# Normalized rows of tiles 10 to 15 transposed by DMA instead of TensorE, and later loads of Wq and Wk

**Profile.** The page is one execution under the profiler, slowest core; times in us unless marked ns, Lnnn a source line. Parts: engine busy times, 40 slices in busy tenths (PEclk is TensorE's granted clock), DMA queues, the critical chain, the costliest instruction groups (busy, mean ns, idle before and its releaser), DMA issues.

```text
span 353.9 us, 5613 instructions; the slowest of 8 cores (350.1 to 353.9 us)
## 1 busy us (share of the span) xinstructions
PE 336.5 (95%) x1818; PEld 165.5 (47%) x1818; DVE 204.5 (58%) x372; ACT 110.7 (31%) x211; POOL 83.2 (24%) x48
## 2 busy tenths in 40 slices
PE   6799799999999999999999999999999999999684
PEld 6654345554444444444444444444445544444241
DVE  1517567750253333331345478787877878787874
ACT  1325233342000000031266243443453444343630
POOL 8100000001000000000022055353455525345552
PEclk9999989999999999999999999999999999999899
DMA  5999999930700000052044146756777674657134
GB/s 127 201 212 209 250 231 244 227 93 2 237 0 1 2 0 2 0 122 62 0 115 99 31 111 162 147 143 162 119 154 190 169 154 138 113 142 178 31 120 178
DMA packets 44668, 43.16 MB, mean 122 GB/s; under 512 B 34016, under 2 KB 34016, under 8 KB 44640
## 3 DMA queue, kind: packets, MB, share of 16 engines
q1 hardware_dynamic: 40336, 34.41, 37.7%
q0 software_dynamic: 4304, 8.39, 14.1%
HBM read 31.52 MB, written 8.39 MB: 113 GB/s over the span
## 4 chain that ended last, share of the span: by engine, by line
PE 82%; DMA 10%; DVE 4%; issue 3%; POOL 1%; ACT 0%; DVEq 0%; ACTq 0%; SPq 0%; POOLq 0%
PE psF L334 24%; PE psF L408 17%; PE psF L424 16%; PE psBF L437 13%; PE psBF L391 8%; DMA wv_sb<-wv 7%; PE psF L352 3%; DMA xbuf<-x 3%; PE psBF L318 1%; DVE st L593 1%; DVE xq L549 1%; POOL wv_sb L275 1%; DVE st L569 1%; DVE st L485 0%; ACT A_sb L699 0%
## 5 line engine op out<-in xcount | busy, mean ns | idle before, releaser
L293 POOL TENSOR_TENSOR x1b<-x,bb_sb 128x1024 f32<-128x1024 f32 x15 | 35.3, 2352 | 164.6 <-DVE x L561 164.6
L408 PE MATMUL psF<-xnT,QT 128*128 128x512 bf16 (+3 forms) x320 | 61.4, 347 | 0.0
L424 PE MATMUL psF<-Vt,AT_sb 128*128 128x512 bf16 x272 | 61.2, 379 | 0.0
L437 PE MATMUL psBF<-wqt_sb,xqT 128*128 128x512 bf16 x240 | 55.7, 386 | 2.7 <-DVE t L586 2.7
L334 PE MATMUL psF<-wv_sb,xnT 128*128 128x512 bf16 x208 | 48.5, 389 | 0.0
L709 ACT ACTIVATE A_sb<-psF,st 128x1024 bf16<-128x1024 f32 (+7 forms) x24 | 20.5, 859 | 84.4 <-DVE st L530 79.0
L408 PEld LDWEIGHTS psF<-xnT,QT 128*128 128x128 bf16 x320 | 30.3, 98 | 30.5
L424 PEld LDWEIGHTS psF<-Vt,AT_sb 128*128 128x128 bf16 x272 | 26.0, 98 | 29.6 <-issue 0.4
L437 PEld LDWEIGHTS psBF<-wqt_sb,xqT 128*128 128x128 bf16 x240 | 23.7, 99 | 31.9 <-issue 4.8
L300 POOL TENSOR_TENSOR outf<-t,x1b 128x1024 f32<-128x1024 f32 x13 | 30.6, 2351 | 16.3 <-DVE t L586 16.3
L561 DVE SCALAR_TENSOR_TENSOR x<-psF,st,xr 128x512 f32<-128x512 f32 x32 | 23.3, 748 | 18.1 <-PE psF L424 17.8
(11 more groups left out here) (61 smaller groups left out, 298.8 us busy)
## 6 DMA issues: line engine op xcount, KB each, us to landing
xbuf<-x SPq DMA_DIRECT2D x16, 512.0 KB, 13.0
xr<-x SPq DMA_DIRECT2D x16, 512.0 KB, 4.7
y<-outf SPq DMA_DIRECT2D x15, 512.0 KB, 3.5
wv_sb<-wv POOLq DMA_DIRECT2D x4, 512.0 KB, 17.5
wqT_sb<-wqT POOLq DMA_DIRECT2D x4, 512.0 KB, 45.7
wkT_sb<-wkT POOLq DMA_DIRECT2D x4, 512.0 KB, 51.2
wqt_sb<-wqt POOLq DMA_DIRECT2D x1, 2048.0 KB, 9.8
wsb_sb<-wsb SPq DMA_DIRECT2D x1, 512.0 KB, 18.7
```

What stands on the lines that cost most here:

```text
L293: g.tensor_add(x1b_of(h)[:], x1[h % 2][:], bb[:]).then_inc(sem["s_x1b"], 1)
L408: ins = te.matmul(psS[k][:, b:b + n], QT[:, kc * S + ti * 128: kc * S + (ti + 1) * 128], xnT[:, c0:c0 + n], start=(kc == 0), stop=(kc == K ...
L424: ins = te.matmul(psMM[:, sl * 512:(sl + 1) * 512], AT_sb[h % 2][:, jj, :], Vt[:, jj * D + sl * 512: jj * D + (sl + 1) * 512], start=(jj = ...
L437: ins = te.matmul(psFF[:, sl * 512:(sl + 1) * 512], xqT_of(j)[:, kc, :], wqt[:, kc * D + sl * 512: kc * D + (sl + 1) * 512], start=(kc == ...
```

**Timings so far.**

| what | value |
|---|---|
| time, median of 3 runs (lowest to highest) | 353.88 us (352.6 to 354.07) |
| the profiled execution: time; span of its slowest core, 0 | 355.48 us; 353.9 us |
| TensorE / VectorE / ScalarE / GpSimd busy in the span | 95% / 58% / 31% / 24% |
| TensorE's longest wait for normalized rows (ends at 41.86 us) | 2.5 us |
| last issue of a row load (tile 15) | 53.7 us |
| values end, Wm begins | 86.16 us |
| share of the 16 DMA engines busy, 0 to 73 us / 80 to 90 us | nearly all / 0.05 |

**Reference program.**

```python
x = L0_attn_x                                   # (8, 2048, 1024) float32
n = layernorm(x)
K, Q, V = n @ Wk, n @ Wq, n @ Wv
scores = einsum('bnd,bmd->bnm', Q, K) / sqrt(1024), causal
x = x + softmax(scores) @ V
n2 = layernorm(x)                               # then an int8 product by rows
s = max(abs(n2), -1) / 127
x = x + round(n2 / s) @ weight_q.T * s * weight_scale + bias
```

**Modification.** The rows of tiles 10 to 15 are transposed by DMA from `xnbuf` straight into `xnT`, issued by SyncE when they are normalized and after all row loads; TensorE's transposes and VectorE's copies of these tiles fall away. TensorE and VectorE wait for the DMA's semaphores instead. GpSimd issues the loads of Wq and Wk only when tile 5's rows have landed. SyncE issues the loads of the mask, the scales and the bias only when the last pair of Wk has landed.

```diff
+NTD = NT - NX                                   # 10
@@ SyncE
+            def transpose_rows(t):
+                sy.dma_start_transpose(
+                    xnT[:].rearrange("p (c s) -> p c s", s=S)[:, :, t * 128:(t + 1) * 128],
+                    xnbuf[t % 3][:]).then_inc(sem[f"d_xT{t % 3}"], 16)
...
+            for t in range(NTD, NT):
+                sy.wait_ge(sem["s_xn"], t + 1)
+                transpose_rows(t)
+
+            sy.wait_ge(sem["d_wk3"], 16)
             sy.dma_start(mask[:], mask_h).then_inc(sem["d_mask"], 16)
             sy.dma_start(wsb[:], wsb_h).then_inc(sem["d_wsb"], 16)
             sy.dma_start(bb[:], bb_h).then_inc(sem["d_bb"], 16)
@@ GpSimd
+            wait_x(g, NX - 1)
             for p in range(4):
                 load_pair(wqTs, wqT_h, p, f"d_wq{p}")
                 load_pair(wkTs, wkT_h, p, f"d_wk{p}")
@@ TensorE
-                if t + 1 < NT:
+                if t + 1 < NTD:
                     transposes(t + 1)
-                te.wait_ge(sem["s_xnT"], t + 1 - NT0)
+                if t < NTD:
+                    te.wait_ge(sem["s_xnT"], t + 1 - NT0)
+                else:
+                    te.wait_ge(sem[f"d_xT{t % 3}"], 16 * n_xT(t))
@@ VectorE
-                wait(v, "s_trx", t - 2)
+                if t - 3 < NTD:
+                    wait(v, "s_trx", t - 2)
+                else:
+                    v.wait_ge(sem[f"d_xT{t % 3}"], 16 * n_xT(t - 3))
...
-                if t > NT0:
+                if NT0 < t <= NTD:
                     copy_out(t - 1)
                 normalize(t)
-            copy_out(NT - 1)
```

More of the change, by code:

```diff
@@ L41 @@
     "d_wk0", "d_wk1", "d_wk2", "d_wk3",
-    "d_x0", "d_x1", "d_x2", "d_x3", "d_x4", "d_x5",
+    "d_xT0", "d_xT1", "d_xT2", "d_x0", "d_x1", "d_x2", "d_x3", "d_x4", "d_x5",
     "d_xr0", "d_xr1", "d_y0", "d_y1", "d_AT0", "d_AT1", "d_xqT0", "d_xqT1",
@@ L216, in wait_x, with n_xT @@
             eng.wait_ge(sem[f"d_x{t % NX}"], 16 * (t // NX + 1))
+        def n_xT(t):
+            return len(range(t, NTD - 1, -3))
         def sync_program(sy):
+            def transpose_rows(t):
+                sy.dma_start_transpose(
+                    xnT[:].rearrange("p (c s) -> p c s", s=S)[:, :, t * 128:(t + 1) * 128],
+                    xnbuf[t % 3][:]).then_inc(sem[f"d_xT{t % 3}"], 16)
             sy.dma_start(ident[:], ident_h).then_inc(sem["d_ident"], 16)
```

**Effect.** Change in run time: +3.8%.

The changed kernel takes 366.81 us (median of 4 runs, 366.47 to 368.01) against 353.38 us beside it: ratio 1.038, 95% interval 1.0349 to 1.041. It is 13.4 us slower; 358.5 us was forecast. The profiled executions took 366.67 us (span 365.1) after and 355.48 us (span 353.9) before. The latter lies 2.1 us above its kernel's median, so the two traces show 11.2 us of the 13.4.

A forecast was written before the change was run, and what follows sets the result against it. TensorE was taken to bound the kernel from 42 to 86 us, with DMA full until about 73. Savings of 6.9 us, outweighed by tile 10's late transpose and a lower clock, put the values' end at 91.4 against 86.2: 358.5 us, range 348 to 367.

The forecast's parts named there:

- the 2.5 us wait and the slow groups: TensorE at tile 6: rows some 4 us earlier remove its 2.5 us wait and slow groups, 5.14 against 3.45 us.
- six tiles' transposes leave TensorE: On TensorE's path, six tiles' transposes come off: 6 x 0.45 = 2.7 us.
- tile 10's transpose first stands behind the row loads of its own queue: On the shared queue, it follows the loads of tiles 14 and 15, whose last rows land at 63.8 us.
- the later stages keep their length: After the values, the later stages were to take as long as before.
- 58.6 was forecast: On TensorE, the time in us at which tile 10's groups could start, given the savings.
- 6.9 forecast: On TensorE, transposes removed plus earlier tile 6 rows: together 6.9 us, values ending at 79.3 instead of 86.2 us.
- the term for the transpose beside the weights: Tile 10's DMA transpose: 3.1 us on a half-empty DMA, twice that or less among weights, landing about 69 us.
- its worse case: On the DMA engines, small packets starve until Wk has landed at about 76 us: about 366 us; no separate chance.
- The term that was too small: On TensorE after standing still some 10 us: about 1.7 us lost to a lower clock, as at 42 us.
- The forecast had 5.2 us here: At the end of the values: 91.4 against 86.2 us, which the prediction gave as 5 us more.

**Why the prediction had the direction right and the size wrong.**

**Main cause.** The changed kernel is 13.4 us slower because tile 10's transpose by DMA, on which TensorE's next groups wait, takes 21.3 us from issue to landing, and TensorE stands still for 16.4 us. The DMA engines serve the queue of the transposes and the queue of Wq and Wk one packet each in turn. From 60 to 70 us they moved 832 and 833 packets, but a transpose is 1056 packets under 512 bytes and a weight packet is about 2 KB, so the weights had 95.8% of the engines' time. With the weights loaded only after the last transpose, every transpose landed in 3.0 to 3.3 us and TensorE waited for none of them; that kernel took 368.59 us, since TensorE then waited 14.0 us for the weights. With the weights' packets cut in half, and nothing else changed, tile 10's transpose landed in 14.5 us and TensorE waited 9.6 us for it. The Trainium skill, page "DMA: Bandwidth & Descriptors", section "Queues, rings and completion order", says that each DMA engine goes round the queues packet by packet; the equal counts, 832 and 833, and 1380 and 1379 with half packets, agree with it.

**What was right.** The direction; that tile 6's rows would land earlier and remove the 2.5 us wait and the slow groups; that six tiles' transposes leave TensorE; that tile 10's transpose first stands behind the row loads of its own queue; and that the later stages keep their length. TensorE was ready for tile 10's groups at 73.63 - 16.41 = 57.22 us, where 58.6 was forecast. Before, it began them at 63.65 us, so 6.4 us were gained up to there, and the remaining tiles save 86.16 - 63.65 - 20.7 = 1.8 us more: 8.2 us, against 6.9 forecast.

**The step that failed.** It was the term for the transpose beside the weights. The forecast took 3.1 us, the landing time of such a transpose in the later loop, allowed "twice that or less" for the weights' large packets, and set this behind the landing of tile 15's rows at 63.8 us: about 69 us. The rows in fact landed at 60.3 us, 3.5 us earlier than forecast, and the transpose then took until 73.39 us, 13.1 us instead of 5. No measured row stood behind the factor of two. It is about what an equal division of the engines' time would give, and the shares before the change, 54.3% and 44.1%, look like one. But those were two queues with packets of similar cost (966 weight packets at 0.21 us and 1057 others at 0.15 us), and the near-equal counts could be read in the same rows; the count of packets is what is shared. The forecast did name starvation by the weights until about 76 us as its worse case, at about 366 us. The landing came near that, as the weights ended, but the transpose's packets were slowed one for one and not stopped. That 366 is so close to 366.81 is in part luck: the worse case had Wm begin at about 98.4 us, and it began at 97.08.

**The term that was too small.** The forecast put the low clock after TensorE's idle time at 1.7 us, the cost after the 2.5 us wait before the change. After 16.4 us of idleness the granted clock was 0.59 of full from 60 to 70 us and 0.56 from 70 to 80 us; from 73.63 us to Wm at 97.08 the six tiles took 23.45 us instead of 20.7, so 2.75 us.

**The sum.** Lost: 16.41 + 2.75 = 19.2 us. Gained: 8.2 us. The difference is 10.9 us, which is the move of Wm's start from 86.16 to 97.08 us. The spans differ by 11.2 us; the timed medians by 13.4, since the profiled execution of the kernel before was 2.1 us above its median. The forecast had 5.2 us here.

**The two halves of the change.** The later loads alone, with all transposes on TensorE, gave 351.65 against 354.13 us: ratio 0.9929 (0.9904 to 0.9954). The DMA transposes alone, with Wq and Wk loaded as early as before, gave 364.77 us: ratio 1.03 (1.0276 to 1.0324). Together, at a ratio of 1.038 (1.0349 to 1.041), they are worse than the second alone. TensorE is ready for tile 10 earlier (57.22 against 60.57 us), but the held-back weights pass beside the transpose for longer (13.1 us behind the landing of tile 15's rows instead of 5.1), so it lands at 73.39 us and not at 71.92.

**Still open.** From its issue at 52.09 us until tile 15's rows landed at 60.3 us, 8.2 of its 21.3 us, tile 10's transpose stood mainly behind row loads in its own queue, which themselves shared the engines with the weights. In the kernel with the transposes alone the rows landed at 66.8 us (issued at 51.5, 15.3 us), so there 11.4 of the 16.5 us passed this way. A kernel with that queue's order changed and the weights kept was not tried, so how much the order alone is worth is not measured.

**What to carry to other kernels.**

Before work moves from an engine to DMA, look at what else the DMA engines carry in that stretch and with what packets: here a transfer of short packets beside a queue of long ones advanced at the other queue's packet rate and took 13.1 us behind the last rows, instead of 3.0 from issue to landing without the weights. Count packets (here 1056 for 128 by 1024 bf16) times the other queue's time per packet (0.184 us, from 60 to 70 us) over 16 engines: 12.1 us as a first estimate, where the forecast's factor of two gave 5. A landing time measured in a quiet stage does not carry over to a crowded one, and freeing the stretch only pays if the load that is pushed back has room later: with the weights loaded behind the last transpose, the kernel took 368.59 us.

**What was not expected of the hardware.**

Cutting the weights' packets from 2 KB to 1 KB lowered their time from 0.184 to 0.105 us each, not to half, so the weights took longer in all. A wait of TensorE for tile 10 that was 6.8 us shorter (9.6 instead of 16.4) therefore left the total hardly different (366.04 against 366.81 us). Also, when the eight loads of Wq and Wk were issued after the last transpose, they took some 30 us, from 75.2 to 105.8 us, though SyncE's queue moved nothing beside them; the kernel before hides this under its values.
